# Householder tridiagonalization: sums and panel sums in one product of ones, five blocks moved to the other order, and the guard folded into the shift

**Profile.** How to read it: one execution, slowest core, us unless ns; L and a number is a source line. 1 busy time by engine, 2 the same in 40 slices (tenths; PEclk the granted TensorE clock), 3 DMA queues, 4 the chain that set the end, 5 groups by cost and what they waited for, 6 DMA issues and landing times. The chain is left out here.

```text
span 10084.1 us, 264375 instructions
## 1 busy us (share of the span) xinstructions
PE 5919.7 (59%) x90802; PEld 4968.5 (49%) x90802; DVE 7637.3 (76%) x39530; ACT 2853.4 (28%) x11797; POOL 3498.2 (35%) x14586
## 2 busy tenths in 40 slices
PE   5889888888777777777666665520000000027866
PEld 5778877777777676666555554410000000014433
DVE  6777777778888888888888888878888888963022
ACT  2222232223333322333333333312223334500100
POOL 2333444443333333444444455521113235600000
PEclk5555555555555555555555555555555555569988
DMA  0000000000000000000000000000000000000000
GB/s 23 1 1 1 1 1 1 1 1 1 1 1 1 1 1 1 1 1 1 1 1 1 1 1 1 1 3 1 0 0 0 0 0 0 0 10 0 19 17 17
DMA packets 103507, 30.07 MB, mean 3 GB/s; under 512 B 81587, under 2 KB 99763, under 8 KB 102838
## 3 DMA queue, kind: packets, MB, share of 16 engines
q1 hardware_dynamic: 102838, 23.96, 1.1%
HBM read 17.31 MB, written 6.64 MB: 2 GB/s over the span
## 5 line engine op out<-in xcount | busy, mean ns | idle before, releaser
L467 PEld LDWEIGHTS banks<-xe,parts 128*128 128x128 bf16 x78336 | 2424.3, 106 | 282.7 <-DVE xe L222 226.1
L467 PE MATMUL banks<-xe,parts 128*128 128x3 bf16 x78336 | 2382.0, 167 | 193.2 <-DVE xe L222 156.3
L473 PE MATMUL banks<-dots,ones 128*128 128x1 f32 x2048 | 600.5, 362 | 902.4 <-DVE dots L145 902.4
L473 PEld LDWEIGHTS banks<-dots,ones 128*128 128x128 f32 x2048 | 513.1, 311 | 989.9 <-DVE dots L145 989.9
L1419 PE MATMUL row<-ident,key 128*128 128x128 f32 x48 | 11.8, 428 | 1528.7 <-DVEq L1345 1528.7
L560 POOL TENSOR_TENSOR pivot_sn<-ident,sn 128x1 f32<-128x1 f32 x1024 | 194.3, 190 | 1758.0 <-DVE sn L252 1758.0
L1419 PEld LDWEIGHTS row<-ident,key 128*128 128x128 f32 x48 | 9.4, 223 | 1533.3 <-DVEq L1345 1533.3
L462 PE MATMUL banks<-dots,ones 128*128 128x1 f32 x2048 | 600.8, 362 | 257.7 <-POOL dots L594 155.2
L488 PE MATMUL banks<-cpart,ones 128*128 128x32 f32 (+3 forms) x2048 | 706.8, 446 | 49.6 <-DVE cpart L230 42.5
L1650 POOL TENSOR_TENSOR B<-B 128x256 f32<-128x256 f32 (+2 forms) x252 | 303.7, 1205 | 1101.2 <-ACT B L1635 1101.2
L462 PEld LDWEIGHTS banks<-dots,ones 128*128 128x128 f32 x2048 | 513.4, 311 | 345.1 <-POOL dots L594 227.7
(11 more groups left out here) (638 smaller groups left out, 15760.0 us busy)
## 6 DMA issues: line engine op xcount, KB each, us to landing
B<-in_adj_dram SPq DMA_DIRECT2D x2, 4096.0 KB, 13.6
B<-in_x_dram SPq DMA_DIRECT2D x8, 512.0 KB, 7.3
out_dram<-B SPq DMA_DIRECT2D x8, 512.0 KB, 6.4
colidx<-index_dram SPq DMA_DIRECT2D x1, 513.0 KB, 3.7
etab_all<-e_row SPq DMA_DIRECT2D x1, 512.5 KB, 3.4
tmp<-scr SPq DMA_DIRECT2D x1, 512.0 KB, 5.3
v_dram<-VW SPq DMA_DIRECT2D x16, 32.0 KB, 2.4
B<-v_dram SPq DMA_DIRECT2D x1, 512.0 KB, 3.6
```

Of the source, the lines that this page charges most:

```text
L467: last = nc.tensor.matmul(av[:, bo, 0:SPLIT], parts[:, k, bi, bo * P:(bo + 1) * P], xe[:, bi, :], start=(k == 0 and bi == kb), stop=(k == ...
L473: nc.tensor.matmul(f_ps, ones[:, :], dots[:, :], start=True, stop=True).then_inc(f_ready, 1)
```

**Timings so far.**

| what | value |
|---|---|
| median of 3 runs | 10095.3 us (10094.04 to 10118.25) |
| the profiled execution | 10085.93 us, span 10084.1 us |
| VectorE (DVE) busy | 7637.3 us (76%) |
| TensorE (PE) busy | 5919.7 us (59%) |
| `correct` L234, 1024 times | 536.2 us |
| `sum_correction` L239, 1024 times | 540.6 us |
| sums L483, PE | 592.6 us |
| panel sums L488, PE | 706.8 us |
| last start of L239 | 6621.7 us |

**Computes.**

```python
A = adj                                     # 1024 x 1024, symmetric
deg = jnp.sum(A, axis=0) + jnp.sum(A, axis=1) - jnp.diagonal(A)
d_inv_sqrt = jnp.where(deg > 0, jax.lax.rsqrt(deg), 0.0)
L_norm = d_inv_sqrt[:, None] * (jnp.diag(deg) - A) * d_inv_sqrt[None, :]
_, U = jnp.linalg.eigh(L_norm)              # the kernel: tridiagonalize first
agg = jnp.einsum('mn,bnd->bmd', U.T, features)
h = jax.nn.relu(agg @ W1 + b1)
out = jnp.einsum('nm,bmd->bnd', U, h @ W2 + b2)
x = _layernorm(x + out)
x = _layernorm(x + second_graph_layer(x, adj))
```

**Change tried.** In the branch for many blocks, where n is over `C_FIRST`, one TensorE product now makes sums and panel sums together where n is 8 or n times w is at most 256; it stands behind the first block of matrix products, or behind the second where n times w is over 448. `C_FIRST` goes from 5 to 4, so that five blocks take this branch. The guard against a zero pair is no longer an operation on the pair: a second copy of sn, with `zero` added, is made right behind sn, and the pair's second element comes from it. VectorE's list is put in another order in both branches.

```diff
-        C_FIRST = 5
+        C_FIRST = 4
+        def together(n, w):
+            return n > C_FIRST and (n == NB or n * w <= 256)
+        def place(n, w):
+            return 1 if n * w > 448 else 0
...
                                 def shift_of(has_pair):
                                     ch.reach(has_pair)
                                     TT(sn[:, :], half[:, :], pair[:, 0:1], ALU.mult).then_inc(sn_ready, 1)
+                                    return ch.done(STT(out=sn_safe[:, :], in0=half[:, :], scalar=pair[:, 0:1], in1=zero[:, :], op0=ALU.mult, op1=ALU.add))
...
-                                def second_of_pair():
-                                    return ch.done(STT(out=pair[:, 1:2], in0=sn[:, :], scalar=al_ps, in1=sn[:, :], op0=ALU.add, op1=ALU.mult))
-                                def guard_pair(has_pair):
-                                    ch.reach(has_pair)
-                                    TS(pair[:, :], pair[:, :], zero[:, 0:1], None, ALU.max).then_inc(g_ready, 1)
+                                def second_of_pair(has_safe):
+                                    ch.reach(has_safe)
+                                    STT(out=pair[:, 1:2], in0=sn_safe[:, :], scalar=al_ps, in1=sn_safe[:, :], op0=ALU.add, op1=ALU.mult).then_inc(g_ready, 1)
...
                                 if n <= C_FIRST:
...
-                                    shift_of(has_pair)
+                                    has_safe = shift_of(has_pair)
                                     sum_correction()
                                     pivot_of_v()
-                                    has_pair = second_of_pair()
+                                    second_of_pair(has_safe)
                                     dve.wait_ge(av_ready, t + 1)
                                     has_summed = sum_av()
-                                    guard_pair(has_pair)
+                                    reciprocals()
                                     finish_ax(has_summed)
-                                    reciprocals()
+                                    has_r = scale_r()
                                     dot_ax()
-                                    scale_r()
-                                    scale_xg(scale_gs())
-                                    has_y = finish_y()
+                                    has_gs = scale_gs(True)
+                                    has_rax = scale_ax(has_r)
+                                    scale_xg(has_gs)
+                                    has_y = mask_y(has_rax)
...
                                 else:
                                     split_rest(split_x())
                                     panel_products()
-                                    shift_of(from_root())
+                                    dve.wait_ge(w_done, t + 1)
+                                    has_pair = from_root()
+                                    correct()
+                                    has_safe = shift_of(has_pair)
+                                    sum_correction()
                                     pivot_of_v()
-                                    guard_pair(second_of_pair())
-                                    dve.wait_ge(w_done, t + 1)
-                                    correct()
+                                    second_of_pair(has_safe)
                                     reciprocals()
-                                    sum_correction()
                                     has_r = scale_r()
                                     if n <= WHOLE_DOT:
+                                        scale_xg(scale_gs(False))
                                         dve.wait_ge(av_ready, t + 1)
                                         finish_ax(sum_av())
                                         dot_ax()
-                                        scale_xg(scale_gs())
-                                        has_y = finish_y()
+                                        dve.wait_ge(column_ready, 3 * t + 2)
+                                        has_y = mask_y(scale_ax(has_r))
...
+                                def all_sums():
+                                    pe.wait_ge(norm_ready, t + 1)
+                                    pe.wait_ge(row_ready, t + 1)
+                                    pe.wait_ge(cpart_ready, t + 1)
+                                    nc.tensor.matmul(banks[:, 4, 0:2 * w + 2], ones[:, :], part_c[:, 0:2 * w + 2], start=True, stop=True).then_inc(sum_ready, 1)
...
                                 for bo in range(kb, NB):
                                     product_parts(t, bo)
-                                    if n > C_FIRST and bo == kb:
+                                    if together(n, w):
+                                        if bo == kb + place(n, w):
+                                            all_sums()
+                                    elif n > C_FIRST and bo == kb:
                                         sums()
-                                    if n > C_FIRST and bo == kb + 1:
+                                    elif n > C_FIRST and bo == kb + 1:
                                         panel_sums()
```

More of the change, by code:

```diff
@@ L97, in tridiagonalize @@
         prod2 = sb("prod2", [P, NB, 2, 2 * PW])
-        cpart, minus_below, scol = sb("cpart", [P, 2, 2 * PW]), sb("minus_below", [P, NB]), sb("scol", [P, NB])
+        part_c, minus_below, scol = sb("part_c", [P, 4 * PW + 2]), sb("minus_below", [P, NB]), sb("scol", [P, NB])
         corr = sb("corr", [P, NB, 2])
@@ L104, in tridiagonalize @@
             "x", "x_rest", "v", "y", "summed", "ax", "column", "zc", "rax", "u", "xg", "av_twice", "below_r", "corr_r", "known", "junk", "junk2"))
-        part, pair, rec = sb("part", [P, 2]), sb("pair", [P, 2]), sb("rec", [P, 2])
-        root, rinv, sgn, half, sn, zero, r, gs, minus_2a, minus_gg, minus_g, pivot_sn, pivot_u, pivot_c, partial, dots, dots2, tiny = (sb(n, [P, 1]) for n in (
-            "root", "rinv", "sgn", "half", "sn", "zero", "r", "gs", "minus_2a", "minus_gg", "minus_g", "pivot_sn", "pivot_u", "pivot_c", "partial", "dots", "dots2", "tiny"))
+        part = part_c[:, 0:2]
+        pair, rec = sb("pair", [P, 2]), sb("rec", [P, 2])
+        root, rinv, sgn, half, sn, sn_safe, zero, r, gs, minus_2a, minus_gg, minus_g, pivot_sn, pivot_u, pivot_c, partial, dots, dots2, tiny = (sb(n, [P, 1]) for n in (
+            "root", "rinv", "sgn", "half", "sn", "sn_safe", "zero", "r", "gs", "minus_2a", "minus_gg", "minus_g", "pivot_sn", "pivot_u", "pivot_c", "partial", "dots", "dots2", "tiny"))
         g = rec[:, 1:2]
@@ L111, in tridiagonalize @@
         av = banks[:, 0, 0:4 * NB].rearrange("p (b o) -> p b o", o=4)
-        c_ps = banks[:, 1, :]
         f_ps = banks[:, 2, 0:1]
@@ L200, in _ @@
                 new_parts(chunks[0], 0, None)
+                apart = 0
                 for kb in range(NB):
@@ L229, in panel_products @@
                                     ch.step(TT(prod[:, 0:w, B], WVn[:, 0:w, B], x[:, B].rearrange("p (o b) -> p o b", o=1).to_broadcast([P, w, n]), ALU.mult))
-                                    V.tensor_reduce(cpart[:, 0, 0:w], prod[:, 0:w, B], AX, ALU.add).then_inc(cpart_ready, 1)
+                                    V.tensor_reduce(part_c[:, 2:w + 2], prod[:, 0:w, B], AX, ALU.add).then_inc(cpart_ready, 1)
+                                c_ps = banks[:, 4, 2:2 * w + 2] if together(n, w) else banks[:, 1, 0:2 * w]
+                                if not together(n, w):
+                                    apart += 1
                                 def correct():
-                                    dve.wait_ge(c_ready, t + 1)
+                                    if not together(n, w):
+                                        dve.wait_ge(c_ready, apart)
                                     TT(prod2[:, B, :, 0:w], VW[:, B, 0:w].rearrange("p b (o n) -> p b o n", o=1).to_broadcast([P, n, 2, w]),
-                                       c_ps[:, 0:2 * w].rearrange("p (q o n) -> p q o n", q=1, o=2).to_broadcast([P, n, 2, w]), ALU.mult).then_inc(vw_read, 1)
+                                       c_ps.rearrange("p (q o n) -> p q o n", q=1, o=2).to_broadcast([P, n, 2, w]), ALU.mult).then_inc(vw_read, 1)
                                 def sum_correction():
@@ L271, in scale_r, with scale_gs @@
                                     return ch.done(TS(r[:, :], rec[:, 0:1], half[:, 0:1], 4.0, ALU.mult, ALU.mult))
-                                def scale_gs():
+                                def scale_gs(with_column):
+                                    if with_column:
+                                        dve.wait_ge(column_ready, 3 * t + 2)
                                     return ch.done(STT(out=gs[:, :], in0=rec[:, 0:1], scalar=g, in1=half[:, :], op0=ALU.mult, op1=ALU.mult))
@@ L291, in dot_ax, with scale_ax, mask_y @@
                                     rows_sum(v[:, B], ax[:, B], dots[:, :], junk[:, B]).then_inc(dots_ready, 1)
```

(56 more changed lines are left out.)

**After the run.** Run time went up by 1.8%.

The kernel after takes 10284.11 us (median of 4 runs, 10272.07 to 10292.08) where the one before takes 10094.67 us beside it: a ratio of 1.0183, 95% interval 1.0169 to 1.0197. It is 189 us slower.

A forecast was written before the change was run, and what follows sets the result against it. Taken as bound: TensorE's products at eight blocks, VectorE's chain from n = 7, w = 64 downward, the stored panel vector at two blocks. Terms -20 + 25 + 115 - 30 = +90 us give 10185 us, range 10095 to 10260.

The forecast's parts named there:

- Five blocks: 128 five-block steps: sums about 1.5 us behind x, then one chain, 6.8 us at w = 48; 115 us lost.
- One to four blocks: 512 steps: next x could come 0.15 us earlier, mostly taken by the stored panel vector's wait; 30 us won.
- the arrival of ax: One to four blocks: ax, which starts the stored panel vector's chain, moves by only 0.04 us.
- Seven and eight blocks: 256 steps: TensorE freed 0.37 us where it bounds, wide stages 0.4 us earlier but 0.6 us added; 20 us won.
- the earlier `correct`: Wide stages, seven and eight blocks: `correct` could start when the panel sums end, 0.4 us earlier.
- Six blocks: Narrow stages win 0.3, wide ones lose 0.5, as gs and xg also move ahead of the dot product; 25 us lost.
- The rival named in the prediction: Five-block order costs half, last 512 steps keep 0.15 us each: near 10040 us; chance of a faster kernel 0.16.

**Why the prediction was right on the side and too small.**

It forecast a slower kernel, 10185 us in a range of 10095 to 10260; the kernel takes 10284.11 us and lies above the range. The sum was +90 us, the measured one +189. All four terms of the sum were too low, by 14 to 43 us each.

**Main cause.** Moving the 128 steps with five blocks to the branch that begins with the products, as the change leaves that branch, is the main cause of the slower kernel: with that move alone taken back the kernel took 10132.54 us, ratio 1.0032 to the kernel before, against 1.0183 with it. At five blocks the trace shows 951.0 us instead of 817.2. In that branch the sums wait until VectorE has split x and made the panel products; in the other one they came first, and the rest of VectorE's chain ran beside TensorE's matrix products.

**Five blocks, forecast +115 us, measured +134.** The prediction said that the sums would start 1.5 us behind x instead of 0.58 and that root, correction, pair, r, gs, xg and the dot product follow in one chain. That is what the trace shows: 1.66 us, and 7.09 us for a step at w = 48 where 6.8 was forecast. It also said that VectorE's chain ends last from n = 7, w = 64 downward. Before the change that was not so at n = 5: in the median VectorE waited 0.99, 0.71 and 0.38 us at w = 16, 32 and 48 for TensorE's matrix products, and this wait hid a part of the later chain: at w = 16 `correct` came 0.80 us later and the step grew by 0.51 us. Runs took parts of the loss apart, one at a time. The move alone, with the branch in its old form, gave 883.0 us: 66 us of loss. Starting from the changed kernel, two products in place of the joint one at five blocks took back 24 us of the stretch, and gs and xg behind the dot product 30 us. So the branch itself, with its late sums, is the largest part, and the joint product's wait for the panel products a smaller one; some 14 us are left that no run separates.

**One to four blocks, forecast -30 us, measured +13.** This is the largest miss, and the step of the prediction that failed is the arrival of ax: it was to come 0.04 us earlier, and with it the stored panel vector. The prediction also said that without the guard the next x could come 0.15 us earlier, and that the wait for the stored vector takes most of this. The lines of a step at n = 2, w = 16, first before (timeline), then after:

```profile
5633.66 0.16 DVE L222 TENSOR_TENSOR xe<-x_rest,xe 128x2 bf16<-128x2 f32 x1 [0.51 <-POOL VW L527]
5633.74 0.15 DVE L243 RECIPROCAL rinv<-root 128x1 f32<-128x1 f32 x1
...
5635.13 0.15 DVE L287 TENSOR_TENSOR ax<-summed,corr 128x2 f32<-128x2 f32 x1
...
5635.43 0.20 POOL L589 TENSOR_TENSOR u<-scol,ax 128x2 f32<-128x2 f32 x1
...
5636.43 0.23 DVE L299 SCALAR_TENSOR_TENSOR x<-xg,banks,y 128x2 f32<-128x2 f32 x1
```

```profile
5814.39 0.16 DVE L230 TENSOR_TENSOR xe<-x_rest,xe 128x2 bf16<-128x2 f32 x1 [0.70 <-POOL VW L553]
5814.47 0.15 DVE L256 RECIPROCAL rinv<-root 128x1 f32<-128x1 f32 x1
...
5815.86 0.16 DVE L300 TENSOR_TENSOR ax<-summed,corr 128x2 f32<-128x2 f32 x1
...
5815.96 0.19 POOL L612 TENSOR_TENSOR scol<-column,sn 128x2 f32<-128x2 f32 x1
...
5816.24 0.23 POOL L615 TENSOR_TENSOR u<-scol,ax 128x2 f32<-128x2 f32 x1
...
5816.95 0.23 DVE L315 SCALAR_TENSOR_TENSOR x<-xg,banks,y 128x2 f32<-128x2 f32 x1 [0.21 <-PE banks L490]
```

The end of the step did become shorter: from ax to the next x it is 1.09 us and was 1.30. But the length of these steps is set by another circle: from the stored vector to the reciprocal, to ax, to GpSimd's u, and from u to the next stored vector. In the medians of this stage the four pieces were 0.31, 1.38, 0.34 and 2.17 us and are 0.31, 1.39, 0.38 and 2.19 us. The earlier x only waits longer for the vector (0.70 us in the median, 0.43 before). From the reciprocal to ax nothing was won although one operation is gone: the copy sn_safe took its place ahead of the correction's sum. GpSimd's column, zc and scol hang on that sum, so u comes a little later behind ax. With the copy made behind the correction's sum, n = 2, w = 16 took 4.23 us instead of 4.27, and one to four blocks 2519.3 us instead of 2532.2. The guard was counted as an operation removed; it is an operation moved onto a path that VectorE and GpSimd share. That the 30 us did not come is shown; that 13 us were lost is hardly shown, as the unchanged code of these blocks took 2519.4 and 2531.4 us in the traces of two kernels.

**Seven and eight blocks, forecast -20 us, measured +3.** The prediction said that one product of ones fewer frees 0.37 us of TensorE, that `correct` starts 0.4 us earlier in the wide stages, and that 0.6 us are added behind `sum_correction`. The first is seen: at w = 16 the steps fell by 0.46 and 0.45 us. The other two are seen at seven blocks: at w = 64, where the sums stay two products, `correct` starts 3.28 us behind x instead of 3.65 and r follows it by 2.82 us instead of 2.12, and the step grew by 0.27 us. At n = 8, w = 64 the earlier `correct` is the step that failed. There the joint product makes the root, and all behind it, wait for the panel products: `correct` starts 4.05 us behind x instead of 3.68, and r follows it by 3.08 us instead of 2.39. VectorE had only 0.26 us to spare there, its wait for the matrix products (1.70 us at w = 16), and the step grew by 0.65 us. What the prediction missed besides is that the next step's head moved too. A step at n = 8, w = 64 of the kernel before and one of the kernel after (timeline):

```profile
345.29 0.22 DVE L299 SCALAR_TENSOR_TENSOR x<-xg,banks,y 128x8 f32<-128x8 f32 x1
345.35 0.59 PE L462 MATMUL banks<-dots,ones 128*128 128x1 f32 x2 [0.32 <-POOL dots L581]
...
345.92 0.68 DVE L229 TENSOR_TENSOR prod<-WVn,x 128x512 f32<-128x512 f32 x1
...
346.72 0.56 PE L483 MATMUL banks<-part,ones 128*128 128x2 f32 x2
...
348.96 1.22 DVE L234 TENSOR_TENSOR prod<-VW,banks 128x1024 f32<-128x1024 f32 x1
```

```profile
626.62 0.23 DVE L315 SCALAR_TENSOR_TENSOR x<-xg,banks,y 128x8 f32<-128x8 f32 x1
626.96 0.58 PE L479 MATMUL banks<-dots,ones 128*128 128x1 f32 x2 [0.52 <-POOL dots L607]
...
627.48 0.69 DVE L237 TENSOR_TENSOR prod<-WVn,x 128x512 f32<-128x512 f32 x1
627.50 1.44 PE L484 MATMUL banks<-xe,parts 128*128 128x3 bf16 x48
...
628.21 0.69 DVE L238 TENSOR_REDUCE part_c<-prod 128x64 f32<-128x512 f32 x1
...
629.04 0.77 PE L511 MATMUL banks<-part_c,ones 128*128 128x130 f32 x2
...
629.85 0.26 ACT L451 ACTIVATE root<-banks,tiny 128x1 f32<-128x1 f32 x1 [1.85 <-PE banks L511]
630.21 0.16 DVE L256 RECIPROCAL rinv<-root 128x1 f32<-128x1 f32 x1 [1.32 <-ACT root L451]
...
630.67 1.21 DVE L247 TENSOR_TENSOR prod<-VW,banks 128x1024 f32<-128x1024 f32 x1
```

GpSimd's work ends later. So VectorE's panel products, which need what ScalarE makes of GpSimd's u, start 0.86 us behind x instead of 0.63, and the joint product waits for their end. The last small product of the step before (L479), which belongs to the stored vector, starts 0.34 us behind x instead of 0.06, and the matrix products behind it in TensorE's list start 0.88 us behind x, not 0.77. The Trainium skill, in PSUM — Partial Sum Buffer, section "Engine vs sequencer instructions", says that matrix products start and complete in program order; the trace agrees, 627.50 behind 626.96. With VectorE's old order put back at six to eight blocks, five blocks in their old branch, and the joint product and new guard kept, the kernel took 10039.05 us, 0.9922 of the kernel before. There the joint product is a gain in the narrow stages (n = 8, w = 16: 7.67 us against 8.13), and at n = 8, w = 64 a loss even with the old order (8.80 against 8.29).

**Six blocks, forecast +25 us, measured +39.** The prediction had narrow stages win 0.3 us a step and wide ones lose 0.5. n = 6, w = 16 fell by 0.15 us, half of that; w = 48 and 64 grew by 0.45 and 0.51 us, as forecast, and w = 32 grew by 0.36 us. The term does not follow from its parts: with w = 16 and 32 as the narrow stages they add up to 13 us, with w = 16 alone to 38. Placing gs and xg behind the dot product took back 26 of the 39 us.

**The rival named in the prediction** was a five-block order at half its cost, with the last 512 steps keeping 0.15 us each. No part of it came: those steps kept nothing. Its time of 10040 us does not follow from its terms either; -20, +25, +57 and -77 us make 10080 us. The range was too narrow at its upper end because errors of 0.08 to 0.15 us a step, over 1024 steps and all with the same sign, add up to 99 us.

**What to carry to other kernels.**

In a loop where every step waits for the last one, joining two small reductions into one frees the engine that makes them (here up to 0.46 us a step), and makes the earlier result wait for the later input; here it paid where that engine ended last, and cost where the chain behind the earlier result did. Cut a step at the few points where the engines meet and look at which piece grows, and which circle of pieces sets the length: here busy time fell on every engine while the kernel became 1.8% slower. An operation that "disappears" is to be looked for where it went, and an operation off one engine's critical piece may stand ahead of what another engine starts from.

**What the runs showed of the hardware.**

- From the end of the root on ScalarE to the start of the reciprocal on VectorE the median is 0.03 us at n = 6 to 8 before, in every stage, and 0.10 us after, although VectorE is idle and waiting in both. What differs in VectorE's list there is a second wait, for the stored panel vector, right ahead; that one is long fulfilled (at 628.96 in the eight-block step shown above, whose root ends at 630.11). With VectorE's old order put back and the wait with it, it is 0.03 us again, and with the new order and the five blocks in their old branch it is 0.10. That a second wait ahead of an operation costs these 0.07 us is argued from the order; no run changed the wait alone.
- The product of ones costs TensorE little more with more columns: 0.56 us for 2 columns behind matrix products, 0.72 us for 98, 0.77 us for 130. Leaving one out freed up to 0.46 us of a TensorE-bound step (8.13 to 7.67 us at n = 8, w = 16).
